# Cross-attention and routed feed-forward on one core: the second half of each ring load of first-layer weights issued from ScalarE's queue

## The chip, the cores and the metric

The kernel runs on one NeuronCore of a Trainium2 chip. The metric is the device time of one execution in microseconds (us), lower is better. Three runs of the kernel before gave 491.16, 488.94 and 491.3 us.

## What is computed

Two batches of 1024 tokens, each a row of 256 float32 values, go through cross-attention over 77 context rows and then through a mixture of eight experts of which each token uses two. Everything is float32 except small counting matrices.

```python
x = x + _L0_xattn_ref(_layernorm(x, axis=-1), ctx_1024, ...)      # 16 heads of 16
x = x + _L0_ffn_ref(_layernorm(x, axis=-1), gate_w, w1, b1, w2, b2)

# in _L0_ffn_ref: D = 256, F = 1024, E = 8, TOP_K = 2
gate_scores = softmax(xf @ gate_w)
topk_scores, topk_idx = top_k(gate_scores, 2)                      # then normalized to sum 1
h = gelu(einsum('td,edf->etf', xf, w1) + b1[:, None, :], approximate=False)
y = einsum('etf,efd->etd', h, w2) + b2[:, None, :]
out = sum over the two chosen experts of score * y
```

## The kernel before

**The two stages.** The first stage walks over 8 pairs of token tiles (2 x 128 tokens a pair) and does layer norm, attention, projection, the second layer norm and the gate. It writes the residual rows to `out_rows`, the normalized rows to `xn2_rows`, and scatters one entry (token number, score) for each token and chosen expert into `slot_table`, a table in DRAM with room for each expert (GpSimd, `scatter`, line 329, the indirect DMA on line 335: four of them for a pair, 128 entries of 8 bytes each). The second stage walks over 39 blocks of 128 slots that all belong to one expert. The stages overlap: the list of blocks is made in three parts (`ROUTED` and `LISTED`, lines 38 and 39), when the routing of pairs 0 to 3, 4 to 5 and 6 to 7 is known. Blocks 0 to 8 are written out one by one in the code (`UNROLLED` is 9) with the rest of the first stage between them; the later blocks run in hardware loops. So the scatters of pairs 5, 6 and 7 are issued while blocks 0 to 5 are under way.

**What one block does.** SyncE loads the 128 table entries (`table_load`, line 263, 1 KB). GpSimd copies the token numbers and gathers the 128 rows (`gather`, line 379). TensorE turns them (`xg_turn`, line 715), VectorE copies the result to `xgTs`. TensorE multiplies by the expert's first-layer weights in 16 matrix products (`up`, line 774; the matmul is line 784; the profile counts each float32 product as two passes, x32). ScalarE applies Gelu in two groups of four (`gelu`, line 531, the activation on line 536). TensorE multiplies by the second-layer weights, which stay on chip (`down`, line 790, the matmul on line 798). VectorE adds the bias and scales (`result`, line 1241), and GpSimd adds the rows to `out_rows` in DRAM by an accumulating indirect DMA (line 394). TensorE's order is up of block n+1, turn of block n+2, down of block n.

**The weight ring.** First-layer weights are 1 MB for each expert: 256 x 1024 float32, held as two halves of 128 rows of the contraction, the index `k`, 512 KB each. `w1b` has three places (`W1_RING`), and block n uses place n % 3. The load for block n+3 may start once block n has been through `up`; that is the semaphore `hT_done`, two counts for each block.

**SyncE's order.** All loads of weights and tables and the stores of the first stage's rows are issued by SyncE, in program order. `table_load` waits on SyncE until its 1 KB has landed (line 268), since the next wait counts on it. A weight load is issued only when the table load ahead of it in the program has landed:

```python
def w1_load(n, place):
    e = sp.value_load(meta[0:1, 0, bass.ds(n, 1)], min_val=0, max_val=EXPERTS - 1)
    sp.dma_start(w1b[:, place, :, :], w1_v[:, bass.ds(KD * e, KD), :]).then_inc(w1_in[place], 16)

def next_weights(n, place):
    sp.wait_ge(s["hT_done"], 2 * n + 2)
    settled(sp)
    w1_load(n + W1_RING, place)

def next_loads(n, place):
    table_load(n + TABLES_AHEAD)      # 6 ahead
    next_weights(n, place)
```

The sequence around the overlap (lines 285 to 308) is: table 0, weights 0, tables 1 and 2, rows of pair 5, weights 1, table 3, rows of pair 6, weights 2, tables 4 and 5, `next_loads(0)` (table 6, weights 3), rows of pair 7, `next_loads(1)` (table 7, weights 4), `next_loads(2)` (table 8, weights 5), a wait for the second part of the list, `next_loads(3)` (table 9, weights 6), and so on.

**ScalarE's order.** After the attention it runs `gelu(0)`, a copy of turned rows (`rows2_turned`, line 497), then `gelu(1)`, the gate's exponential (`gate_exp`, line 501), `gelu(2)` and so on up to block 8, and then a loop over blocks 9 to 38 (lines 540 to 559).

Of the kernel before, what the change touches and what calls it, by code (L numbers as in the profile page):

```python
# [16 lines left out]
EXPERTS, FF = 8, 1024  # L17
# [9 lines left out]
KD = D // P  # L27
# [4 lines left out]
BLOCKS = 2 * TOKENS // P + EXPERTS - 1  # L32
# [6 lines left out]
LISTED = tuple(4 * r - (EXPERTS - 1) for r in ROUTED[:-1]) + (BLOCKS,)  # L39
UNROLLED = LISTED[0]  # L40

BLOCK_STEPS = 2
W1_RING = 3
# [18 lines left out]
def xattn_moe_kernel(nc, x, ctx_in, c_first, q_w, k_w, wvT, c_rope, woT, out_b, gate_w, w1, b1, w2, b2,  # L62
# [5 lines left out]
    with ExitStack() as ctx:  # L68
        def sb(name, shape, dt=F32):
            return ctx.enter_context(nc.sbuf_tensor(name, shape, dt))  # L70

        def sem(name):
            return ctx.enter_context(nc.semaphore(name))
# [24 lines left out]
        w1b = sb("w1b", [P, W1_RING, KD, FF])  # L98
# [53 lines left out]
        meta = sb("meta", [1, 2, BLOCKS], I32)  # L152
# [15 lines left out]
            table_in idx_ready xgT_done xgTs_ready hT_done  # L168
            gelu_done y_done yb_ready block_steps y_ready added""".split()
        s = {n: sem(n) for n in names}  # L170
        w1_in = [sem(f"w1_in{n}") for n in range(W1_RING)]
        s_done, low_ready, exp_done = ([sem(f"{n}{third}") for third in range(len(THIRDS))]
                                       for n in ("s_done", "low_ready", "exp_done"))
        scattered = [sem(f"scattered{n}") for n in range(2)]
# [21 lines left out]
        def settled(eng):  # L196


            eng.sem_inc(s["paced"], 1)
# [3 lines left out]
                work(p, *part)  # L203

        w1_v = w1.rearrange("e (k p) f -> p (e k) f", p=P)
        block = ctx.enter_context(nc.Block(no_gpsimd_drain=True))

        @block.sync
        def _(sp):
# [47 lines left out]
                    xn2[:]).then_inc(xn2_stored[group_of(t)], 16)  # L257

            def w1_load(n, place):
                e = sp.value_load(meta[0:1, 0, bass.ds(n, 1)], min_val=0, max_val=EXPERTS - 1)  # L260
                sp.dma_start(w1b[:, place, :, :], w1_v[:, bass.ds(KD * e, KD), :]).then_inc(w1_in[place], 16)

            def table_load(n):
                start = sp.value_load(meta[0:1, 1, bass.ds(n, 1)], min_val=0, max_val=SLOTS - P)  # L264
# [6 lines left out]
            def next_weights(n, place):  # L271
                sp.wait_ge(s["hT_done"], 2 * n + 2)
                settled(sp)
                w1_load(n + W1_RING, place)

            def next_loads(n, place):
                table_load(n + TABLES_AHEAD)
                next_weights(n, place)
# [8 lines left out]
            listed(0)  # L287
            table_load(0)
            w1_load(0, 0)
            table_load(1)  # L290
            table_load(2)
            rows_store(PAIRS - 3)
            w1_load(1, 1)
            table_load(3)
            rows_store(PAIRS - 2)
# [13 lines left out]
            for n in range(BLOCKS - TABLES_AHEAD, BLOCKS - W1_RING):  # L309
                next_weights(n, n % W1_RING)  # L310
# [129 lines left out]
        def _(act):  # L440
            def bank_to(buf, bank):
                return nc.scalar.copy(buf[:].rearrange("p a b n -> p (a b n)"), bank[:])
# [54 lines left out]
            def rows2_turned(r):  # L497
                act.wait_ge(s["xn2T_done"], r + 1)
                bank_to(xn2Ts, tail_bank).then_inc(s["xn2Ts_ready"], 1)

            def gate_exp(r):
                act.wait_ge(s["lsub_ready"], r + 1)
                nc.scalar.activation(pg[:], lsub[:], ACT.Exp).then_inc(s["gexp_done"], 1)
# [27 lines left out]
            def gelu(n, place):  # L531
                e = act.value_load(meta[0:1, 0, bass.ds(n, 1)], min_val=0, max_val=EXPERTS - 1)
                for a in range(2):
                    act.wait_ge(s["hT_done"], 2 * n + a + 1)
                    for j in range(4 * a, 4 * a + 4):
                        last = nc.scalar.activation(hTs[:, place, j, :], hT_banks[a][:, (j % 4) * P:(j % 4 + 1) * P],  # L536
                                                    ACT.Gelu, bias=b1s[:, bass.ds(KF * e + j, 1)])
                    last.then_inc(s["gelu_done"], 1)

            act.wait_ge(s["meta_ready"], 1)  # L540
            act.wait_ge(s["b1_in"], 16)
            gelu(0, 0)
            rows2_turned(PAIRS - 2)
            for n in range(1, UNROLLED):
                if n >= W1_RING:
                    act.wait_ge(s["y_done"], n - W1_RING + 1)
                gelu(n, n % W1_RING)
                if n == 1:
                    gate_exp(PAIRS - 2)
                if n == 2:  # L550
                    rows2_turned(PAIRS - 1)
                if n == 3:
                    gate_exp(PAIRS - 1)
            act.wait_ge(s["meta_ready"], len(ROUTED))
            with act.Fori(UNROLLED // W1_RING, BLOCKS // W1_RING) as m:
                for place in range(W1_RING):
                    n = W1_RING * m + place
                    act.wait_ge(s["y_done"], n - W1_RING + 1)
                    gelu(n, place)

        @block.tensor
        def _(pe):
# [208 lines left out]
            def expert_of(n):  # L771
                return pe.value_load(meta[0:1, 0, bass.ds(n, 1)], min_val=0, max_val=EXPERTS - 1)

            def up(n, m, place):

                pe.wait_ge(w1_in[place], 16 * m + 16)
                pe.wait_ge(s["xgTs_ready"], n + 1)
                for j in range(KF):
                    if j % 4 == 0 and isinstance(n, int) and n == 0:
                        pe.wait_ge(exp_done[j // 4], 2 * PAIRS)  # L780
                    elif j % 4 == 0:
                        pe.wait_ge(s["gelu_done"], 2 * n + j // 4 - 1)
                    for k in range(KD):
                        last = mm(hT_banks[j // 4][:, (j % 4) * P:(j % 4 + 1) * P],  # L784
                                  w1b[:, place, k, j * P:(j + 1) * P], xgTs[:, k, :],
                                  start=k == 0, stop=k == KD - 1)
                    if j % 4 == 3:
                        last.then_inc(s["hT_done"], 1)
# [14 lines left out]
            def up_next(n):  # L803
                up(n, n // W1_RING, n % W1_RING)

            def blocks(m):
                for j in range(W1_RING):
                    n = W1_RING * m + j
                    e = expert_of(n)
                    up(n + 1, m + (j + 1) // W1_RING, (j + 1) % W1_RING)  # L810
                    xg_turn(m + (j + 2) // W1_RING, (j + 2) % W1_RING)
                    down(n, j, e)
# [30 lines left out]
            for n in range(BLOCKS - W1_RING, BLOCKS):  # L843
                e = expert_of(n)
                if n + 1 < BLOCKS:
                    up(n + 1, (n + 1) // W1_RING, (n + 1) % W1_RING)
                if n + 2 < BLOCKS:
                    xg_turn((n + 2) // W1_RING, (n + 2) % W1_RING)
                down(n, n % W1_RING, e)
# [506 lines left out]
```

## Time and profile before

| what | value |
|---|---|
| median of three runs | 491.16 us (488.94 to 491.3) |
| the profiled execution's own time | 492.77 us |
| its span, first to last instruction | 491.0 us |
| mean granted TensorE clock | 0.97 of full speed |
| TensorE busy | 450.1 us, 92% |
| VectorE, ScalarE, GpSimd busy | 44%, 41%, 34% |
| SyncE's hardware queue q1 | 59.48 MB |
| ScalarE's hardware queue q10 | 0.79 MB |

The profiled execution is 1.6 us above the median of the runs, and its time is 1.8 us above its span. Times in the profile are us from the start of the span; PE is TensorE's matmul, DVE is VectorE, ACT is ScalarE, POOL is GpSimd. SPq and ACTq are the instruction streams that issue DMAs on SyncE and ScalarE. "Idle before" says how long an engine waited and what released it.

### The profile page before, as it was taken

How to read it: one execution, taken by the hardware profiler on the slowest of the kernel's cores; microseconds unless marked ns; L12 is line 12 of the kernel's file. 1: busy time of each engine (PE TensorE's matmuls, PEld its weight loads, DVE VectorE, ACT ScalarE, POOL GpSimd, SP SyncE). 2: the span in 40 equal slices, each digit the busy share in tenths (PEclk: the TensorE clock that was granted, in tenths of full speed). 3: DMA queues.
4: the chain of work that ended last, by engine and by line, in shares of the span. 5: the costliest groups of instructions: out<-in, count | busy, mean ns of one | idle time of the engine just before them, and what ended most of it. 6: DMA issues, size and time to landing. Idle time of an engine off the chain costs nothing.

```text
span 491.0 us, 10416 instructions
## 1 busy us (share of the span) xinstructions
PE 450.1 (92%) x2991; PEld 407.3 (83%) x2992; DVE 213.9 (44%) x796; ACT 203.7 (41%) x694; POOL 167.4 (34%) x185
## 2 busy tenths in 40 slices
PE   7679899999999868878989999999999999999994
PEld 6459788878787857778979999999999999999993
DVE  4877989999999630551311211112112121121111
ACT  3247676776685632432313323322322332332330
POOL 5021013252431351451734334333433433433122
PEclk9879999999999996988999999999999999999999
DMA  8308970301200644555767676567666667667411
GB/s 280 86 9 268 348 297 14 45 22 23 44 25 0 99 151 140 135 140 160 139 142 205 203 209 168 178 192 214 201 205 180 165 190 203 154 182 208 108 23 22
DMA packets 45237, 70.91 MB, mean 144 GB/s; under 512 B 12411, under 2 KB 33685, under 8 KB 45045
## 3 DMA queue, kind: packets, MB, share of 16 engines
q1 hardware_dynamic: 35877, 59.48, 39.7%
q0 software_dynamic: 8512, 10.26, 12.1%
q10 hardware_dynamic: 816, 0.79, 0.5%
q8 instruction: 15, 0.25, 0.3%
q14 instruction: 17, 0.14, 0.1%
HBM read 60.74 MB, written 10.80 MB: 146 GB/s over the span
## 4 chain that ended last, share of the span: by engine, by line
PE 57%; DVE 17%; DMA 15%; SPq 4%; issue 4%; ACT 1%; POOL 0%; DVEq 0%; POOLq 0%
PE bank L784 23%; PE bank L798 23%; DMA table<-slot_table 11%; PE bank L614 3%; PE bank L638 3%; PE bank L652 2%; DVE low L982 2%; DMA w1b<-in 2%; PE bank L718 1%; PE bank L646 1%; DVE xn L875 1%; SPq L264 1%; DVE bst L864 1%; DMA xall<-in 1%; PE bank L626 1%
## 5 line engine op out<-in xcount | busy, mean ns | idle before, releaser
L784 PEld LDWEIGHTS bank<-xgTs,w1b 128*128 128x128 f32 x1248 | 150.9, 199 | 17.9 <-DMA w1b<-in 16.2
L784 PE MATMUL bank<-xgTs,w1b 128*128 128x128 f32 x1248 | 152.3, 282 | 14.5 <-DMA w1b<-in 14.5
L536 ACT ACTIVATE hTs<-bank,b1s 128x128 f32<-128x128 f32 x312 | 88.5, 369 | 177.4 <-PE bank L784 177.3
L798 PE MATMUL bank<-w2s,hTs 128*128 x624 | 141.2, 379 | 0.7 <-DVE yb L1244 0.7
L798 PEld LDWEIGHTS bank<-w2s,hTs 128*128 128x128 f32 x624 | 115.6, 190 | 15.2 <-issue 1.1
L394 POOL DMA_INDIRECT out<-ys,sidx x39 | 62.0, 1590 | 131.3 <-DVE gs L1252 106.6
L1244 DVE TENSOR_TENSOR yb<-bank,b2s 128x256 f32<-128x256 f32 x39 | 16.6, 425 | 119.5 <-PE bank L798 118.3
L481 ACT ACTIVATE probs<-bank,low 128x77 f32<-128x77 f32 x256 | 59.7, 347 | 4.5 <-DVE low L982 4.1
L1236 DVE COPY xgTs<-bank 128x256 f32<-128x256 f32 x39 | 16.5, 424 | 91.7 <-PE bank L718 91.5
L385 POOL DMA_INDIRECT xg<-xn_rows,gidx x39 | 39.3, 1007 | 32.1 <-POOL gidx L382 32.1
L614 PE MATMUL bank<-kz,qTs 128*128 128x308 f32 (+2 forms) x128 | 43.1, 448 | 3.7 <-ACT probs L481 3.0
L638 PE MATMUL bank<-vpack,pTs 128*128 128x136 f32 (+1 forms) x320 | 43.0, 285 | 0.9 <-ACT pTs L490 0.9
L638 PEld LDWEIGHTS bank<-vpack,pTs 128*128 128x128 f32 (+1 forms) x320 | 40.7, 194 | 2.8 <-ACT pTs L490 1.5
L335 POOL DMA_INDIRECT slot_table<-entry,slots x32 | 31.6, 987 | 32.0 <-DVE slots L1117 20.9
L318 POOL TENSOR_TENSOR bst<-bst,power 128x2 f32<-128x2 f32 x16 | 11.3, 706 | 75.5 <-DVE bst L869 72.4
L982 DVE TENSOR_REDUCE low<-bank 128x6 f32<-128x462 f32 (+1 forms) x48 | 27.7, 576 | 2.5 <-PE bank L614 2.5
L490 ACT COPY pTs<-bank 128x384 f32<-128x384 f32 x64 | 24.4, 443 | 3.9 <-PE bank L626 3.6
L614 PEld LDWEIGHTS bank<-kz,qTs 128*128 128x128 f32 x128 | 20.2, 198 | 6.1 <-ACT probs L481 4.0
L626 PE MATMUL bank<-early,probs 128*128 128x128 f32 (+1 forms) x160 | 22.8, 273 | 0.4 <-issue 0.4
L626 PEld LDWEIGHTS bank<-early,probs 128*128 128x128 f32 (+1 forms) x160 | 18.2, 139 | 4.0 <-issue 4.0
L382 POOL COPY gidx<-table 128x1 int32 (+1 forms) x39 | 9.1, 234 | 36.1 <-DMA table<-slot_table 15.1
L875 DVE TENSOR_SCALAR xn<-xall,bst 128x256 f32<-128x256 f32 x32 | 12.8, 441 | 16.5 <-PE bank L646 11.5
(136 smaller groups left out, 382.0 us busy)
## 6 DMA issues: line engine op xcount, KB each, us to landing
w1b<-in SPq DMA_DIRECT2D x39, 1024.0 KB, 5.9
w2s<-in SPq DMA_DIRECT2D x8, 1024.0 KB, 12.5
out<-xall SPq DMA_DIRECT2D x8, 256.0 KB, 7.5
xn_rows<-xn SPq DMA_DIRECT2D x8, 256.0 KB, 5.5
xall<-in SPq DMA_DIRECT2D x1, 1536.0 KB, 10.1
b2s<-in SPq DMA_DIRECT2D x1, 1024.0 KB, 11.3
w1b<-in ACTq DMA_DIRECT2D x3, 256.0 KB, 4.6
table<-slot_table SPq DMA_DIRECT2D x39, 1.0 KB
```

The lines of the kernel that those rows point to most:

```text
L335: nc.gpsimd.indirect_dma_start(slot_table, bass.IndirectOffsetOnAxis(ap=slots[:, r % 2, j, k:k + 1], axis=0), entry[:, r % 2, j, k, :], No ...
L385: nc.gpsimd.indirect_dma_start(xg[:, place, :], None, xn2_rows, bass.IndirectOffsetOnAxis(ap=gidx[:, place:place + 1], axis=0)).then_inc(g ...
L394: nc.gpsimd.indirect_dma_start(out_rows, bass.IndirectOffsetOnAxis(ap=sidx[:, place:place + 1], axis=0), ys[:, place, :], None, compute_op ...
L481: last = nc.scalar.activation(probs[:, j, h // HPC, h % HPC * KEYS:(h % HPC + 1) * KEYS], score_banks[third][:, (h - lo) * KEYS:(h - lo + ...
L490: nc.scalar.copy(pTs[:, c, first:last, :].rearrange("p n q -> p (n q)"), turn_banks[part][:, 0:(last - first) * P]).then_inc(s["pTs_ready" ...
L536: last = nc.scalar.activation(hTs[:, place, j, :], hT_banks[a][:, (j % 4) * P:(j % 4 + 1) * P], ACT.Gelu, bias=b1s[:, bass.ds(KF * e + j, 1)])
L614: last = mm(score_banks[third][:, at:at + (hi - lo) * KEYS], qTs[:, lo // HPC, j * P:(j + 1) * P], kz[p // PAIRS_B][:, lo:hi, :].rearrange ...
L626: done = nc.tensor.transpose(turn_banks[part][0:hi - lo, (n - first) * P:(n - first + 1) * P], probs[:, j, c, lo:hi], ident)
L638: last = mm(o_bank[:, group * c:group * (c + 1)], pTs[0:hi - lo, c, n, :], vpack[b][0:hi - lo, c, n, :], start=n == 0, stop=n == len(PACKS ...
L784: last = mm(hT_banks[j // 4][:, (j % 4) * P:(j % 4 + 1) * P], w1b[:, place, k, j * P:(j + 1) * P], xgTs[:, k, :], start=k == 0, stop=k == ...
L798: last = mm(y_bank[:, 0:D], hTs[:, place, j, :], w2s[:, bass.ds(KF * e + j, 1), :].rearrange("p a d -> p (a d)"), start=j == 0, stop=j == ...
L982: v.tensor_reduce(low[:, j, lo:hi], score_banks[third][:, 0:(hi - lo) * KEYS].rearrange("p (h n) -> p h n", n=KEYS), AX.X, ALU.min).then_i ...
```

## The change

Each 1 MB load becomes two loads of 512 KB, one for each half `k`, each with its own semaphore for each place. For blocks 0, 1 and 2 SyncE issues both. From block 3 on SyncE issues half 0 where it issued the whole load, and ScalarE issues half 1 in its own queue, right after the Gelu of block n. For this ScalarE reads the expert's number for block n+3 into a register, so it waits for the second part of the list ahead of the Gelu of block 6. ScalarE's loop ends three blocks earlier, and the last three Gelus are written out. TensorE waits for both halves before `up`.

```diff
--- before.py
+++ after.py
@@ -168,7 +168,7 @@
             table_in idx_ready xgT_done xgTs_ready hT_done
             gelu_done y_done yb_ready block_steps y_ready added""".split()
         s = {n: sem(n) for n in names}
-        w1_in = [sem(f"w1_in{n}") for n in range(W1_RING)]
+        w1_in = [[sem(f"w1_in{k}{n}") for n in range(W1_RING)] for k in range(KD)]
         s_done, low_ready, exp_done = ([sem(f"{n}{third}") for third in range(len(THIRDS))]
                                        for n in ("s_done", "low_ready", "exp_done"))
         scattered = [sem(f"scattered{n}") for n in range(2)]
@@ -203,6 +203,11 @@
                 work(p, *part)
 
         w1_v = w1.rearrange("e (k p) f -> p (e k) f", p=P)
+
+        def half_load(eng, n, place, k):
+            e = eng.value_load(meta[0:1, 0, bass.ds(n, 1)], min_val=0, max_val=EXPERTS - 1)
+            eng.dma_start(w1b[:, place, k:k + 1, :], w1_v[:, bass.ds(KD * e + k, 1), :]).then_inc(w1_in[k][place], 16)
+
         block = ctx.enter_context(nc.Block(no_gpsimd_drain=True))
 
         @block.sync
@@ -257,8 +262,8 @@
                     xn2[:]).then_inc(xn2_stored[group_of(t)], 16)
 
             def w1_load(n, place):
-                e = sp.value_load(meta[0:1, 0, bass.ds(n, 1)], min_val=0, max_val=EXPERTS - 1)
-                sp.dma_start(w1b[:, place, :, :], w1_v[:, bass.ds(KD * e, KD), :]).then_inc(w1_in[place], 16)
+                for k in range(KD):
+                    half_load(sp, n, place, k)
 
             def table_load(n):
                 start = sp.value_load(meta[0:1, 1, bass.ds(n, 1)], min_val=0, max_val=SLOTS - P)
@@ -271,7 +276,7 @@
             def next_weights(n, place):
                 sp.wait_ge(s["hT_done"], 2 * n + 2)
                 settled(sp)
-                w1_load(n + W1_RING, place)
+                half_load(sp, n + W1_RING, place, 0)
 
             def next_loads(n, place):
                 table_load(n + TABLES_AHEAD)
@@ -540,11 +545,15 @@
             act.wait_ge(s["meta_ready"], 1)
             act.wait_ge(s["b1_in"], 16)
             gelu(0, 0)
+            half_load(act, W1_RING, 0, 1)
             rows2_turned(PAIRS - 2)
             for n in range(1, UNROLLED):
                 if n >= W1_RING:
                     act.wait_ge(s["y_done"], n - W1_RING + 1)
+                if n + W1_RING == LISTED[0]:
+                    act.wait_ge(s["meta_ready"], 2)
                 gelu(n, n % W1_RING)
+                half_load(act, n + W1_RING, n % W1_RING, 1)
                 if n == 1:
                     gate_exp(PAIRS - 2)
                 if n == 2:
@@ -552,11 +561,15 @@
                 if n == 3:
                     gate_exp(PAIRS - 1)
             act.wait_ge(s["meta_ready"], len(ROUTED))
-            with act.Fori(UNROLLED // W1_RING, BLOCKS // W1_RING) as m:
+            with act.Fori(UNROLLED // W1_RING, BLOCKS // W1_RING - 1) as m:
                 for place in range(W1_RING):
                     n = W1_RING * m + place
                     act.wait_ge(s["y_done"], n - W1_RING + 1)
                     gelu(n, place)
+                    half_load(act, n + W1_RING, place, 1)
+            for n in range(BLOCKS - W1_RING, BLOCKS):
+                act.wait_ge(s["y_done"], n - W1_RING + 1)
+                gelu(n, n % W1_RING)
 
         @block.tensor
         def _(pe):
@@ -773,7 +786,8 @@
 
             def up(n, m, place):
 
-                pe.wait_ge(w1_in[place], 16 * m + 16)
+                for k in range(KD):
+                    pe.wait_ge(w1_in[k][place], 16 * m + 16)
                 pe.wait_ge(s["xgTs_ready"], n + 1)
                 for j in range(KF):
                     if j % 4 == 0 and isinstance(n, int) and n == 0:
```

## Rows read from the trace of the kernel before

**Rows 1.** Page, costliest groups: the first product and the Gelu, with the idle time before.

```profile
L784 PE MATMUL bank<-xgTs,w1b 128*128 128x128 f32 x1248 | 152.3, 282 | 14.5 <-DMA w1b<-in 14.5
...
L536 ACT ACTIVATE hTs<-bank,b1s 128x128 f32<-128x128 f32 x312 | 88.5, 369 | 177.4 <-PE bank L784 177.3
```

**Rows 2.** Chain that ended last (start, us, what): first product of blocks 9 and 38.

```profile
263.02 3.57 PE bank L784 x32
...
473.12 3.57 PE bank L784 x32
```

**Rows 3.** Windows: busy time of each engine, granted clock, DMA share, GB/s.

```profile
core 0: us, PE busy (x) PEld busy (x) DVE busy (x) ACT busy (x) POOL busy (x), PEclk, DMA share, GB/s
...
204.00:208.00 4.00, 1.99 (x14) 1.45 (x13) 1.39 (x8) 0.59 (x1) 0.95 (x1) 1.00 0.96 287
208.00:212.00 4.00, 3.57 (x20) 3.57 (x21) 2.46 (x20) 0.10 (x1) 1.60 (x1) 0.66 0.53 167
...
300.00:400.00 100.00, 100.00 (x692) 94.31 (x691) 18.00 (x68) 31.92 (x112) 38.96 (x42) 1.00 0.65 190
```

**Rows 4.** Timeline of PE, 174 to 256 us: products, idle before in brackets.

```profile
186.49 6.54 PE L784 MATMUL bank<-xgTs,w1b 128*128 128x128 f32 x32 [6.62 <-DMA w1b<-in]
...
205.73 0.63 PE L646 MATMUL bank<-early,xn 128*128 128x128 f32 x4 [0.36 <-DVE pos L1097]
208.43 5.47 PE L784 MATMUL bank<-xgTs,w1b 128*128 128x128 f32 x32 [2.07 <-DMA w1b<-in]
...
214.80 3.62 PE L798 MATMUL bank<-w2s,hTs 128*128 x16
222.25 5.47 PE L784 MATMUL bank<-xgTs,w1b 128*128 128x128 f32 x32 [3.84 <-DMA w1b<-in]
...
231.40 3.73 PE L784 MATMUL bank<-xgTs,w1b 128*128 128x128 f32 x32
...
247.97 3.84 PE L784 MATMUL bank<-xgTs,w1b 128*128 128x128 f32 x32 [1.92 <-DMA w1b<-in]
```

**Rows 5.** Timeline of SP's queue: weight loads of blocks 1, 3, 4, 5 and 7.

```profile
176.80 0.39 SPq L261 DMA_DIRECT2D w1b<-in  x1
...
202.21 0.40 SPq L261 DMA_DIRECT2D w1b<-in  x1
...
211.84 0.40 SPq L261 DMA_DIRECT2D w1b<-in  x1
...
223.42 0.38 SPq L261 DMA_DIRECT2D w1b<-in  x1
...
237.30 0.39 SPq L261 DMA_DIRECT2D w1b<-in  x1
```

**Rows 6.** Chain that ended last, 150 to 256 us: table loads; a weight issue's first step.

```profile
197.11 1.72 DMA table<-slot_table
...
204.43 6.53 DMA table<-slot_table
...
211.11 0.27 SPq L260
...
213.30 9.06 DMA table<-slot_table
...
224.66 4.08 DMA table<-slot_table
```

**Rows 7.** Waits of SP's queue, longest in total (us, times, longest).

```profile
SPq L199 <- DMA table<-slot_table: 166.5, 38, 10.5
```

**Rows 8.** Timeline of POOL: first scatter of pair 6 and of pair 7.

```profile
212.05 0.98 POOL L335 DMA_INDIRECT slot_table<-entry,slots  x1 [0.30 <-issue]
...
235.38 0.98 POOL L335 DMA_INDIRECT slot_table<-entry,slots  x1 [0.30 <-PE bank L718]
```

**Rows 9.** DMA issues: count, KB each, median us to landing.

```profile
w1b<-in SPq DMA_DIRECT2D x39, 1024.0 KB, 5.9
...
slot_table<-entry,slots POOLq DMA_INDIRECT x32, 7.3
```

**Rows 10.** Timeline of ACT: Gelu of block 0.

```profile
177.55 2.17 ACT L536 ACTIVATE hTs<-bank,b1s 128x128 f32<-128x128 f32 x8
```

## The prediction

> **What bounds the kernel now.** I read the costliest groups first. The first product has 14.5 us of idle time before it, all of it put down to the weight load, and the Gelu has 177 us of idle time, waiting for TensorE [rows 1]: ScalarE has room, TensorE is the bound, and the weight loads are what holds it up. Next, where. In the chain that ended last, the first products of blocks 9 and 38 start at 263.02 and 473.12 us, 29 blocks apart, so a block takes 7.245 us [rows 2]; between 300 and 400 us TensorE is busy for all of it at full clock [rows 3]. In that part, nearly half the span, nothing about loads can be won. The waits lie before 256 us: TensorE's timeline shows 6.62 us ahead of block 1, 2.07 ahead of block 3, 3.84 ahead of block 4, 1.92 ahead of block 7, in sum 14.45, so all 14.5 [rows 4]. Behind three of them the product itself is slower, 6.54, 5.47 and 5.47 us against 3.73 for block 5 [rows 4], and the granted clock of 208 to 212 us is 0.66 [rows 3], a mix of the two levels (2.4 and 1.2 GHz). After the 1.92 us wait it was 3.84: that one cost no clock.
>
> Why are the loads late? Block 0 had been through the first product by 178 us, as its Gelu runs from 177.55 [rows 10], yet weights 3 are issued at 202.21 [rows 5]. What SyncE does meanwhile is wait: 166.5 us in all in 38 waits for the 1 KB table loads [rows 7]. A table load takes 1.72 us with nothing ahead of it, 4.08 behind a weight load, 6.53 behind a weight load and the rows of pair 7, 9.06 behind a weight load with four scatters about [rows 6, 8]. So the chain is: weights, then a table queued behind them, then the next weights. Its steps from 202.21 to 237.30 us [rows 5] are what TensorE runs into.
>
> **The change, part by part.**
>
> Removed from SyncE's queue: 512 KB of each load from block 3 on. The window 204 to 208 us moves 287 GB/s at a DMA share of 0.96 [rows 3]; at that rate 512 KB (524 KB in thousands) take 1.8 us. A table load behind a half then takes 4.08 - 1.8 = 2.3 us at best and 4.08 at worst, where ScalarE's half is moved in the same window; I take 2.7, nearer the best, as ScalarE issues 2 us after `hT_done` and SyncE runs behind it. A half lands after 6.22 - 1.8 = 4.4 us (208.43 - 202.21 for the whole load of block 3) [rows 4, 5]; the bounds are 1.72 + 1.8 = 3.5 and the median of a whole, 5.9 [rows 6, 9].
>
> Added on SyncE: a second register load and issue for blocks 0, 1 and 2. From the start of the register load to the end of the issue one takes 211.11 to 212.24, 1.1 us [rows 5, 6]. Two stand before block 1's last bytes: 0 (landing is set by the scatters of pair 5 anyway) to 2.2 us. I take 1.0. Block 1's wait, the largest, is thus not shortened but lengthened; the third, with weights 2, has cover, since block 2 doesn't wait now.
>
> Added on ScalarE: register load and issue, 1.1 us a block by the same rows, ahead of the next Gelu. The cover is the idle time, 177.3 / 39 = 4.5 us a block [rows 1]. What queues behind it in the overlap are the turned-row copies and the gate's exponentials, at most 1.1 us later; VectorE works on the routing there and I cost it at 0. Without cover it would be 1.1 us once. The new wait for the list's second part, ahead of Gelu 6, is at 0: table 9, which SyncE issues behind the same wait, leaves at 224.66 [rows 6], and Gelu 6 comes with the product of block 6, after 231.4. The last Gelus outside the loop: 0. One more semaphore wait a block on TensorE is at 0: the two that stand ahead of the product now leave it busy for 100.00 of 100 us [rows 3].
>
> Moved: block 3's second half leaves at about 181 us, after Gelu 0 ends at 179.7 [rows 10], block 4's at about 198, block 5's at about 205. By then SyncE's half is the only late one.
>
> Now the waits in order, in times of the profiled execution.
> - Block 3. TensorE is ready at 206.36 [rows 4], plus 1.0 from block 1 is 207.4. SyncE's half goes out at 203.2 and lands at 207.6. Start 207.6, not 208.43. The idle time ahead of it falls from 2.07 to 0.2 us, so I take the product at full clock: 3.8 for 5.47. Ahead by 2.5 us at its end (bounds: -1 and 2.8).
> - Block 4. The work between ends at 218.42 now [rows 4], 215.9 then. Table 7 is 1.8 us sooner for the half ahead of it, less the 1.0: SyncE's half goes out at about 211.1. It lands at 215.5 if the scatters of pair 6, from 212.05 on [rows 8], don't hold it, and at 221.5 if they hold it as they held the whole load, 222.25 - 211.84 = 10.4 us [rows 4, 5]. A scatter takes 7.3 us to land [rows 9], so most of the half is through before them: I take 6.3, to 217.4. Start 4.85 us sooner, and with an idle time of 1.5 us, below the 1.92 that cost no clock, 1.6 us back in the product. Ahead by 6.5.
> - Block 5. TensorE is there at 224.9. Table 8, out at 212.3, takes 9.06 - 1.8 = 7.3 us beside the scatters, weights follow at 220.7 and land at 225.1. Ahead by 6.3.
> - Blocks 6 and 7. The scatters of pair 7 now fall near 226 us and lengthen one table load again: weights 7 leave near 236 and land near 240.5, TensorE is there at 239.6. Start 240.6 instead of 247.97: ahead by 7.3.
> - Block 8 onward: weights before TensorE; the pace of 7.245 us holds, and what is ahead stays.
>
> Sum: 492.77 - 7.3 = 485.5 us for the profiled execution. It stands 1.6 us above the median; from the median it is 491.16 - 7.3 = 483.9, and I give **484.0 us**. What is late next is SyncE's table chain still, then TensorE.
>
> **A rule against it.** The trace has a table load of 1 KB at 4.08 us behind a weight load and at 1.72 alone [rows 6], so order within a queue costs something. The Trainium skill, DMA: Bandwidth & Descriptors, section Rules for kernel authors, says that spreading DMAs over the issuing engines brings no bandwidth, as all run on the same 16 DMA engines; by it only issue time is saved, and the sum would be about 0. No run here shows yet which holds.
>
> **The rivals.**
> 1. *Shared engines, no change.* ScalarE's half moves in the window in which SyncE's table waits, and takes from it what the shorter queue gave: table loads stay at 4.08 to 9.06 us, and the halves land with the whole's 5.9. For it: a DMA share of 0.96 at 204 to 208 us [rows 3]. Against it: halves 3 and 4 leave 20 and 13 us before SyncE's, in other windows. Left are the 1.0 us and something back at block 3: 491 to 492, 491.5. Chance 0.12. The page's rule is this case.
> 2. *The scatters hold the half.* Block 4 starts at 221.5, and the tables 8 and 10 take their 9 to 10 us. Gained: 2.5 at block 3, then what SyncE's chain is shorter by where nothing is held, 1 to 2 us: gain 3 to 4.5, 487.4. For it: a 10.4 us landing and the 1.92 us before block 7, both beside scatters [rows 4, 5, 8]. The Trainium skill (same page, section Queues, rings and completion order) says a completion lands only after every earlier write of that DMA engine, across queues; that speaks for this case, and no row shows single writes. Chance 0.20.
> 3. *Nothing waits after block 1.* From 207.4 TensorE needs 3.8 + 0.8 + 0.2 + 3.5 to block 4, 7.5 to block 5, 3 x 7.245 to block 8: 244.9, against 255.5. Gain 10.6, 480.6. It needs each held table to be half as long. Chance 0.07.
> 4. *Slower: block 1.* Two more issues on SyncE (2.2 us) and block 3's second half, out at 181 us while block 1's weights are in flight (1.8 us), push block 1 by 4.0 us, from 186.49 to 190.5, and table 3, rows 6 and weights 2 with it. If block 4 is held until 222 as in rival 2 the rest gives back nothing: 495.2. It decides from the point where block 1 starts after 189 us and block 3 no sooner than 208.43. For it: SyncE is on the chain there, and pair 5's scatters are in flight. Against: weights 1 waited for scatters more than for bytes. Chance 0.06.
>
> That the change does nothing at all is ruled out: half of 36 loads leave in another queue, earlier.
>
> **How the numbers follow.** Forecast (gain 5 to 9) 0.55, rivals 0.12, 0.20, 0.07, 0.06. A measurement of this kernel can tell about 0.5% from no change, 2.5 us. Faster by more: the forecast, rival 3, and nine tenths of rival 2, 0.80. Within: rival 1 and the rest of rival 2, 0.14. Slower: rival 4, 0.06. The range reaches from rival 3 to beyond rival 2, 480.5 to 489.5; left out are rivals 1 and 4, 0.18.
>
> **What would show each step.** In the profile after: weights from ScalarE's queue x36 of 512 KB, near 181, 198 and 205 us; SyncE's waits for tables well below 166.5 us; a whole of 2.7 us for a table load outside the scatters; the idle time before the first product at 8 to 10 us, nearly all ahead of block 1, and 7.245 us a block from block 9 on; two slow products fewer. Wrong: block 1 later than 189 us; table loads still above 4 us with ScalarE's half in flight; block 4 at 221 us or later; a longer period of the later blocks, if Gelu or the gather comes late.

## The result, and the profile after

The changed kernel takes 489.33 us (median of 17 runs, 485.16 to 497.5), the kernel before 491.3 us (17 runs, 488.94 to 496.0). The ratio is 0.994, interval 0.9917 to 0.9964: about 2.9 us faster, not the 7.3 us of the forecast. The ratio and its interval leave out the executions in the slower of two states, so it is not quite the quotient of the two medians, which lie 2.0 us apart.

The idle time ahead of the first product fell from 14.5 to 11.5 us. The page after, the groups that answer to [rows 1], and the two sizes of weight load that answer to [rows 9]:

```profile
L798 PE MATMUL bank<-xgTs,w1b 128*128 128x128 f32 x1248 | 151.2, 281 | 11.5 <-DMA w1b<-in 11.5
L541 ACT ACTIVATE hTs<-bank,b1s 128x128 f32<-128x128 f32 x312 | 88.9, 369 | 171.7 <-PE bank L798 171.3
...
w1b<-in SPq DMA_DIRECT2D x42, 512.0 KB, 4.4
w1b<-in ACTq DMA_DIRECT2D x36, 512.0 KB
```

Timeline of PE after, first products of blocks 1 to 4 and 8 (answers to [rows 4]):

```profile
184.61 3.81 PE L798 MATMUL bank<-xgTs,w1b 128*128 128x128 f32 x32 [2.82 <-DMA w1b<-in]
...
198.42 6.10 PE L798 MATMUL bank<-xgTs,w1b 128*128 128x128 f32 x32 [5.09 <-DMA w1b<-in]
...
209.13 3.84 PE L798 MATMUL bank<-xgTs,w1b 128*128 128x128 f32 x32
...
221.04 6.72 PE L798 MATMUL bank<-xgTs,w1b 128*128 128x128 f32 x32 [3.54 <-DMA w1b<-in]
...
253.17 3.73 PE L798 MATMUL bank<-xgTs,w1b 128*128 128x128 f32 x32
```

Wait and product together, before against after: block 1 took 13.16 us and takes 6.63, block 2 took 3.82 (no wait) and takes 11.19, block 3 took 7.54 and takes 3.84, block 4 took 9.31 and takes 10.26, block 7's 1.92 us of wait are gone. In TensorE's time, more than half of what blocks 1, 3 and 7 gain is given back at block 2, which did not wait before. But TensorE waits 3.54 us ahead of block 4 all the same, so block 4's start is set by SyncE's half and not by block 2. Behind the waits of blocks 2 and 4 the products are slow, 6.10 and 6.72 us; from 198 to 204 us the granted clock is 0.56, where it was 1.00 before. Block 8 starts at 253.17 instead of 255.51 us, and the later blocks keep their pace.

SP's queue after, issues of the weight halves of blocks 3, 4 and 5 (answers to [rows 5]):

```profile
205.03 0.34 SPq L209 DMA_DIRECT2D w1b<-in  x1
...
213.99 0.37 SPq L209 DMA_DIRECT2D w1b<-in  x1
...
223.69 0.34 SPq L209 DMA_DIRECT2D w1b<-in  x1
```

Table load 4 in the chain of the kernel before, 150 to 256 us:

```profile
191.78 4.53 DMA table<-slot_table
```

The chain after, 150 to 256 us: table loads 4 and 7, and what released block 4 (answers to [rows 6]); and the waits of SP's queue (answers to [rows 7]):

```profile
191.66 7.48 DMA table<-slot_table
...
208.37 4.74 DMA table<-slot_table
...
213.99 7.00 DMA w1b<-in
```

```profile
SPq L199 <- DMA table<-slot_table: 168.0, 39, 7.9
```

SyncE's halves leave no earlier than its whole loads did (202.21, 211.84, 223.42) [rows 5], and its waits for tables are 168.0 us against 166.5 [rows 7]. Table load 4, which stands behind weights 2 in both kernels, takes 7.48 us against 4.53; table load 7, behind SyncE's half and the rows of pair 7, takes 4.74 against 6.53. Block 4's half of the bytes takes 7.0 us to land. ScalarE's halves, in the timeline of ACT after, those of blocks 3, 4 and 5:

```profile
181.05 0.37 ACTq L209 DMA_DIRECT2D w1b<-in  x1
...
191.30 0.37 ACTq L209 DMA_DIRECT2D w1b<-in  x1
...
205.70 0.35 ACTq L209 DMA_DIRECT2D w1b<-in  x1
```

Set beside SyncE's: block 4's half leaves at 191.30, just as SyncE has issued block 2's two halves (two issues in 1.93 us from 188.97) behind the rows of pair 6; block 5's leaves at 205.70, 0.7 us behind SyncE's half of block 3.

### The profile page after: what moved, and what is told of

Read it like the earlier page. It is cut to its first block, busy times and chain, and to the rows that moved or that the text cites. A ratio compares the mean times of both kernels' runs of the same rounds, so it can differ in the third digit from the quotient of the medians.

```text
span 488.4 us, 10706 instructions
## 1 busy us (share of the span) xinstructions
PE 447.6 (92%) x2991; PEld 405.3 (83%) x2992; DVE 214.0 (44%) x796; ACT 204.2 (42%) x694; POOL 167.2 (34%) x185
## 3 DMA queue, kind: packets, MB, share of 16 engines
q0 software_dynamic: 8512, 10.26, 13.3%
## 4 chain that ended last, share of the span: by engine, by line
PE 61%; DVE 19%; DMA 10%; issue 4%; SPq 4%; ACT 1%; POOL 0%; DVEq 0%; POOLq 0%
PE bank L798 26%; PE bank L812 25%; DMA table<-slot_table 7%; DVE low L996 3%; PE bank L665 2%; PE bank L651 2%; PE bank L627 2%; PE bank L731 2%; DMA w1b<-in 1%; PE bank L659 1%; DVE xn L889 1%; DVE bst L878 1%; DMA xall<-in 1%; SPq L269 1%; DVE qc L923 1%
## 5 line engine op out<-in xcount | busy, mean ns | idle before, releaser
L798 PE MATMUL bank<-xgTs,w1b 128*128 128x128 f32 x1248 | 151.2, 281 | 11.5 <-DMA w1b<-in 11.5
L651 PEld LDWEIGHTS bank<-vpack,pTs 128*128 128x128 f32 (+1 forms) x320 | 39.6, 190 | 2.7 <-ACT pTs L495 1.5
L323 POOL TENSOR_TENSOR bst<-bst,power 128x2 f32<-128x2 f32 x16 | 11.3, 707 | 76.2 <-DVE bst L883 67.9
L889 DVE TENSOR_SCALAR xn<-xall,bst 128x256 f32<-128x256 f32 x32 | 12.8, 442 | 15.8 <-DMA xn_rows<-xn 14.9
```

Of the source, the lines that this page charges most:

```text
L651: last = mm(o_bank[:, group * c:group * (c + 1)], pTs[0:hi - lo, c, n, :], vpack[b][0:hi - lo, c, n, :], start=n == 0, stop=n == len(PACKS ...
```

## The experiments

Two theories. **A**: ScalarE's halves for blocks that are needed much later ride beside the loads that TensorE needs next, and the scatters hold block 4's half anyway. **B**: the wait ahead of block 2 is chance, and the time hangs on SyncE's order alone. Runs 5, 6 and 9 leave work out and do not compute the right result. Ratios are against the kernel before on the same chip; lines that share a letter shared a chip and its runs of before.

| run | median us | ratio | interval | idle ahead of first product, us |
|---|---|---|---|---|
| 1, changed kernel again (a) | 489.2 | 0.9932 | 0.9899 to 0.9966 | 12.4 |
| 2, split, SyncE issues both (a) | 495.35 | 1.0069 | 1.0033 to 1.0105 | 13.7 |
| 3, whole load from ScalarE (a) | 479.12 | 0.9729 | 0.968 to 0.9778 | 6.8 |
| 4, halves to block 11 only (a) | 489.98 | 0.9969 | 0.9931 to 1.0007 | 8.2 |
| 5, before, no scatters 6, 7 (b) | 483.95 | 0.9892 | 0.9853 to 0.9931 | 6.9 |
| 6, changed, no scatters 6, 7 (b) | 484.8 | 0.9869 | 0.9819 to 0.9919 | 8.0 |
| 7, block 4's half later (b) | 490.2 | 0.9983 | 0.9947 to 1.0018 | 10.9 |
| 8, whole loads for 0 to 2 (c) | 486.93 | 0.9915 | 0.9881 to 0.995 | 11.8 |
| 9, ScalarE's half dropped (c) | 482.82 | 0.9828 | 0.9772 to 0.9883 | 6.9 |
| 10, blocks 1, 2 from ScalarE (c) | 485.31 | 0.9852 | 0.9807 to 0.9898 | 11.3 |
| 11, both halves from ScalarE (d) | 483.3 | 0.9849 | 0.9797 to 0.9901 | 8.5 |
| 12, block 2 from ScalarE (d) | 479.76 | 0.9783 | 0.9736 to 0.983 | 4.1 |

The idle time is of one profiled execution each and scatters more than the time does.

**Run 1, the changed kernel again.** No edit.

> The changed kernel once more, as the yardstick on this chip. Both theories: 0.990 to 0.997 of the kernel before. Theory A (ScalarE's early halves take the DMA engines from SyncE's late loads, and scatters still hold block 4's half): a wait of 2 us or more ahead of block 2 or 3, and 3 to 4 us ahead of block 4. Theory B (the wait ahead of block 2 in the profile after was chance): no wait ahead of block 2.

The ratio is as in the first measurement. Its profile has the waits in other places: 4.45 us ahead of block 1, 2.58 ahead of block 2, 3.29 ahead of block 3 and 1.20 ahead of block 4. Block 2 waits again, and block 4 less than theory A said.

**Run 2, the split alone.**

```diff
-                half_load(sp, n + W1_RING, place, 0)
+                w1_load(n + W1_RING, place)          # both halves, and none on ScalarE
```

> Two halves of 512 KB for every block, both issued by SyncE, ScalarE issues none. It prices the split by itself. SyncE gains 1.15 us of issue for each block in a chain of which four steps lie ahead of block 4. If SyncE's chain is what TensorE waits for (both theories): 1.004 to 1.012 of before, 493 to 497 us, waits ahead of blocks 3 and 4 longer by 1 to 3 us. If the scatters alone set them: 1.000 to 1.003.

1.0069: the split by itself costs some 3.4 us. SyncE's timeline shows the price, 1.49 us from the first issue to the end of the second, of which the second register load and issue are 1.1:

```profile
213.36 1.49 SPq L209 DMA_DIRECT2D w1b<-in  x2
```

Its table waits are 137.7 us in sum, less than before, although the kernel is slower: the second issue takes time in which SyncE would otherwise have waited. The sum of those waits is no measure of how late SyncE is. Block 2 does not wait here. Block 3 waits 3.31 us, as expected, but block 4 only 0.65, against the expectation, and block 6 waits 2.77; the profile names no releaser for these three. Taking the second half off SyncE is then worth 1.0069 to 0.9932, some 1.4%, and half of that only pays back what the split cost.

**Run 3, the whole load from ScalarE.**

```diff
             def next_weights(n, place):
-                sp.wait_ge(s["hT_done"], 2 * n + 2)
-                settled(sp)
-                half_load(sp, n + W1_RING, place, 0)
+                pass
...
                 gelu(n, n % W1_RING)
-                half_load(act, n + W1_RING, n % W1_RING, 1)
+                whole_load(act, n + W1_RING, n % W1_RING)   # 1 MB, one semaphore
```

> The whole 1 MB load from block 3 on is issued by ScalarE after its Gelu, SyncE issues only blocks 0, 1, 2 and the tables. Theory A: no wait from block 3 on, but blocks 1 and 2 wait longer, as 1 MB and not 512 KB rides beside their loads: 484 to 487 us, waits ahead of blocks 1 and 2 of 8 to 13 us in sum. Theory B: no cost ahead of block 2, 480 to 483 us. If order within SyncE's queue does not matter to the tables: SyncE's waits for tables stay near 167 us; if it does, they fall below 120 us.

0.9729, 13 us faster than before and better than either theory said. PE's timeline of this run, blocks 1 to 4:

```profile
185.21 3.84 PE L798 MATMUL bank<-xgTs,w1b 128*128 128x128 f32 x32 [3.50 <-DMA w1b<-in]
...
196.83 5.46 PE L798 MATMUL bank<-xgTs,w1b 128*128 128x128 f32 x32 [2.88 <-DMA w1b<-in]
...
206.88 3.74 PE L798 MATMUL bank<-xgTs,w1b 128*128 128x128 f32 x32
...
214.97 3.73 PE L798 MATMUL bank<-xgTs,w1b 128*128 128x128 f32 x32
```

From block 3 on nothing waits, though the same bytes move and block 2 does wait, as theory A has it; the waits of blocks 1 and 2 are 6.4 us in sum, less than its 8 to 13. Block 3's load leaves at 180.96 and block 4's at 192.15 us, not at 202 and 212. SyncE's waits for tables are 137.9 us in this run, between the two values expected.

**Run 4, ScalarE's halves up to block 11 only**, later ones whole from SyncE.

```diff
-                half_load(sp, n + W1_RING, place, 0)
+                if isinstance(n, int) and n < UNROLLED:
+                    half_load(sp, n + W1_RING, place, 0)
+                else:
+                    whole_load(sp, n + W1_RING, place)
```

> ScalarE issues the second half for blocks 3 to 11 only; from block 12 on SyncE issues the whole 1 MB as before. Both theories: as the changed kernel within 0.3%, since from block 9 on TensorE waits for no load. If part of the loss came from the later blocks (ScalarE or the gather late): faster than the changed kernel by over 0.3%.

0.9969 beside 0.9932, intervals that overlap: no sign that the later blocks lose anything. Whether they gain a little stays open.

**Runs 5 and 6, without the scatters of pairs 6 and 7**, in the kernel before and in the changed one.

```diff
+                if r >= PAIRS - 2:
+                    return
...
-                    sp.wait_ge(scattered[n], 32 * ROUTED[k])
+                    sp.wait_ge(scattered[n], 32 * min(ROUTED[k], PAIRS - 2))
```

> The kernel before without the eight scatters of pairs 6 and 7: their tokens' table entries are left at the padding, so the second stage works on padding rows for them, with the same number of blocks. If the scatters hold the loads of blocks 4 and 7 (theory A): the 3.84 us ahead of block 4 and 1.92 ahead of block 7 fall below 1 us, and the time falls by 5 to 8 us, to 0.984 to 0.990. If the table chain alone sets them: by less than 2 us.

> The changed kernel without the same eight scatters. If they are what ate the gain of the change at block 4 (theory A): no wait ahead of block 4, 482 to 485 us, below the kernel before without them by 1 to 3 us only. If the gain was lost ahead of block 2: the wait ahead of block 2 stays.

The scatters cost the kernel before 1.1%, and its blocks 4 and 7 no longer wait. The change gives it no measurable gain then: 0.9869 beside 0.9892, the medians the other way round. The intervals leave room for the 0.6% that it gained with the scatters, but not for the 1.5% of the forecast. So the scatters do not explain by themselves why the change gained little. In run 6 block 4 does not wait, and block 2 waits 4.88 us; the second line of the expectation held. SyncE issues block 4's half at 215.29 us there and the product starts at 218.69, so without scatters the half lands within 3.4 us, where it took 7.0 with them.

**Run 7, block 4's half after Gelu 2**, with block 5's.

```diff
-                half_load(act, n + W1_RING, n % W1_RING, 1)
+                if n == 2:
+                    half_load(act, 1 + W1_RING, 1, 1)
+                if n != 1:
+                    half_load(act, n + W1_RING, n % W1_RING, 1)
```

> The changed kernel, with block 4's second half issued after Gelu 2 and not after Gelu 1, so that it is not in flight beside block 2's load. Theory A: the wait ahead of block 2 (5.09 us in the profile after) falls by 1 to 3 us, the time by 1 to 2 us against the changed kernel. Theory B: no change within 0.3%.

PE's timeline of this run, blocks 2 and 3:

```profile
196.30 3.81 PE L801 MATMUL bank<-xgTs,w1b 128*128 128x128 f32 x32 [0.73 <-issue]
...
210.51 6.76 PE L801 MATMUL bank<-xgTs,w1b 128*128 128x128 f32 x32 [5.66 <-DMA w1b<-in]
```

The three table loads behind weights 2 are also quicker than in the changed kernel: 9.28 us from the first to the end of the last issue, against 11.13. The wait put to weights ahead of block 2 is gone (0.73 us stay, for which the profile names no releaser), and one of 5.66 us stands ahead of block 3, whose half SyncE issued at 202.30, between ScalarE's two from 201.59 on. The time did not fall (0.9983), against theory A's second claim; its interval overlaps run 1's. In this profile the moved half only falls on the next load.

**Run 8, one issue each for blocks 0 to 2.**

```diff
             def w1_load(n, place):
-                for k in range(KD):
-                    half_load(sp, n, place, k)
+                whole_load(sp, n, place)
```

> The changed kernel, with blocks 0, 1 and 2 loaded by one 1 MB issue each as before, so that SyncE's three extra issues are gone. If they are what the change pays (split by SyncE alone cost 1.0069): 0.985 to 0.990, 2 to 4 us below the changed kernel. If they hide behind transfers, as taken at 1.0 us: within 0.3% of the changed kernel (0.9932).

0.9915 beside 0.9932 in another comparison. That is 0.8 us, as the second line has it and near the 1.0 us taken; the intervals are too wide to exclude 3 us.

**Run 9, ScalarE's half not loaded.**

```diff
-            half_load(act, W1_RING, 0, 1)          # and the two others
...
-                    pe.wait_ge(w1_in[k][place], 16 * m + 16)
+                pe.wait_ge(w1_in[0][place], 16 * m + 16)
+                pe.wait_ge(w1_in[1][place], 16)
```

> The changed kernel without ScalarE's halves: from block 3 on the second half of the weights is not loaded at all, and the product goes over the old one. SyncE's queue holds exactly what it holds in the changed kernel. If ScalarE's halves in flight are what keeps SyncE's half at 5 to 7 us and its table waits at 161 to 168 us: table waits of 90 to 125 us, a half landed in 3.5 to 4.4 us, no wait ahead of blocks 5 to 8, and 483 to 486 us (0.982 to 0.989). If the issue order alone sets it: table waits above 150 us and 488 to 490 us.

Waits of SP's queue in this run, and table loads 4 and 7 of the chain:

```profile
SPq L199 <- DMA table<-slot_table: 119.7, 39, 8.4
SPq L199 <- PE bank L795: 57.7, 25, 6.1
```

```profile
188.49 5.04 DMA table<-slot_table
...
202.26 4.11 DMA table<-slot_table
```

SyncE's program is that of the changed kernel to the instruction. The ratio is 0.9828, against 0.9915 in run 8 on the same chip and 0.9932 in run 1, and ScalarE's issues are no rival for that gain, as run 3 has all 36 of them and is faster still. Table load 4 takes 5.04 us, not 7.48 (7.67 in run 1), and block 2 does not wait. Block 3's half leaves at 199.42 and block 4's at 207.26; 2.4 us of that is an earlier start, as the first table load left at 156.70 and not at 159.06. So ScalarE's halves in flight do hold up SyncE's chain. The sum of the table waits, which falls to 119.7 from 161.0 (run 1) and 168.0 us (after), does not show it: from 204 to 256 us it is 32.7 against 32.4 after, and nearly all the difference lies between 262 and 430 us (58.1 against 103.9), where TensorE waits for no load. Most of the 25 waits for TensorE lie there too: SyncE has caught up in the loops, where nothing is to be gained. Table load 7 takes 4.11 us, with no half of ScalarE's about. The median of SyncE's halves to landing is 4.1 us, 4.4 after and 5.3 in run 1. Small waits stay ahead of blocks 3, 4 and 5 (0.22, 1.26 and 0.87 us), the last against the expectation.

**Run 10, blocks 1 and 2 from ScalarE too**, ahead of Gelu 0.

```diff
-            w1_load(1, 1)
-            w1_load(2, 2)
...
+            whole_load(act, 1, 1)
+            whole_load(act, 2, 2)
             gelu(0, 0)
```

> The whole load on ScalarE as in the third run, and blocks 1 and 2 from ScalarE too, ahead of its first Gelu. If what is left in the third run is only that SyncE reaches the loads of blocks 1 and 2 behind its tables and row stores: the wait ahead of block 2 goes, the one ahead of block 1 stays at 3 to 6 us since three loads are queued at 176 us with four scatters about, 473 to 477 us (0.962 to 0.970). If the 16 DMA engines are the limit there: 478 to 482 us.

0.9852, slower than run 3; both numbers of the expectation were missed. PE's timeline and the chain of this run:

```profile
192.14 5.93 PE L798 MATMUL bank<-xgTs,w1b 128*128 128x128 f32 x32 [11.28 <-DVE xgTs L1250]
```

```profile
176.47 13.87 DMA xn_rows<-xn
```

Block 1 waits 11.28 us, not for weights but for its turned rows: the store of pair 5's rows, 256 KB, took 13.87 us beside 2 MB issued at 176.14 us, a third megabyte at 181.05 and the four scatters of pair 5 from 178.35, and VectorE's next step waits for it. Which of these holds it up the run does not separate.

**Run 11, both halves from ScalarE**, split as in the changed kernel.

```diff
+            def both_loads(n, place):
+                for k in range(KD):
+                    half_load(act, n, place, k)
```

> Both halves from block 3 on are issued by ScalarE, each 512 KB, with the three split loads of SyncE as in the changed kernel. The only thing that moves against the changed kernel is half 0, out of SyncE's order. If the place of half 0 in SyncE's order is what keeps the change small: 0.970 to 0.980, close to the third run (0.9729), no wait from block 3 on. If sharing the 16 DMA engines is: no better than 0.990.

0.9849, between the two values expected. Nothing waits from block 3 on, so half 0's place in SyncE's order is what kept those waits. But block 2 waits 4.57 us and the ratio is well above run 3's: two halves are not one whole. The 1.2% between the two runs (separate comparisons, intervals apart) is put to the split on both queues together, the only edit between them.

**Run 12, block 2 from ScalarE after Gelu 0**, otherwise run 3.

```diff
-            w1_load(2, 2)
...
             gelu(0, 0)
+            whole_load(act, 2, 2)
```

> As the third run, and block 2's whole load from ScalarE too, after Gelu 0. If block 2's wait in the third run (2.88 us and a product of 5.46 us) is only SyncE's order: it goes, and block 1's wait grows by 0 to 2 us; 0.964 to 0.972. If a load ahead of its need holds up the table and the gather, as with blocks 1 and 2 (0.9852): 0.975 to 0.985, with the wait ahead of block 1 or 2 put to the gathered rows.

0.9783, no better than run 3 (0.9729, intervals overlap). The time is that of the second value expected, but the waits are not: no wait is put to gathered rows. Block 1 waits 3.01 us for its weights and its product is slow at 6.77; ahead of block 2 stand 1.12 us for which the profile names no releaser. Run 3 stays the best.

## Why the forecast was too large

**The bound and the place** were right. All that the change moved lies before 256 us; the later blocks keep their pace (PE is busy for 100.00 of 100 us from 300 to 400 us in the kernel after too). That the range held the time, 489.33 with 489.5 as its end, is luck: the gain came to less than half of what was forecast.

**The step that failed** is the overlap, the sentences under Moved: block 4's half leaves ScalarE "at about 198", and "By then SyncE's half is the only late one". It left at 191.30 us, 0.4 us behind weights 2 and just ahead of table load 4, and the sum charged nothing for that company. What the profile after shows instead, beside the forecast:

| | forecast | after |
|---|---|---|
| table load 4, us | as before, 4.53 | 7.48 |
| block 2, wait and product, us | 0 and 3.82 | 5.09 and 6.10 |
| SyncE's half of block 3 leaves at | 203.2 | 205.03 |
| SyncE's half of block 4 leaves at | 211.1 | 213.99 |
| block 4 starts at | 217.4 | 221.04 |
| block 4, product, us | 3.84 | 6.72 |

Block 4 starts 3.6 us late by the forecast and gets no clock back, 2.9 us more; 1.5 us of this come back, most of it because blocks 5 and 7 do not wait the 1.2 us that the forecast gave them. That leaves 5.0 us at block 8, where 7.3 had been forecast and 2.3 are left. At block 6 the kernel after is no further than the one before (238.68 against 238.64), though its block 0 had started 1.9 us later; the 2.3 us come from the wait ahead of block 7 that is gone.

Of the 2.9 us by which SyncE's half of block 4 is late, 1.8 stand already at block 3's: table load 4 took 2.95 us more, and it had left 1.1 us sooner than the forecast had it. Most of the rest is the register load ahead of table load 7 (1.52 us, 0.32 before, 1.09 and 1.03 in runs 1 and 9), whose cause is open.

The sizes of the other steps in SyncE's queue held: table load 7 was to be 1.8 us shorter than 6.53, and took 4.74 us; block 4's half was to land in 6.3 us beside the scatters, and took 7.0 (run 9: within 6.2, 207.26 to 213.44). The 2.7 us "outside the scatters" do not enter the sum.

**What shows the cause.** Run 9 takes ScalarE's halves away and leaves SyncE's queue as it is. Table load 4 is then 5.04 us, block 2 does not wait, and the kernel reaches 0.9828, a gain of 8.4 us, somewhat more than the sum of 7.3. That it is block 4's half in particular is argued from the profiles. Seven have a ScalarE load for block 4 issued within 3 us behind SyncE's weights 2 (after, runs 1, 3, 4, 6, 8, 11; in runs 10 and 12 block 2's load itself is ScalarE's); six of them wait for weights ahead of block 2, by 2.0 to 5.1 us, and need 9.5 to 12.8 us from the first to the end of the last issue of table loads 4 to 6. Run 4 is the exception: no wait, 7.6 us. Where no such load is near (before, runs 2, 5, 9) nothing waits there, and the three take 7.6 to 8.7 us. Run 7 moves that half; the wait goes to block 3 and the time does not fall. That fits bytes which hold up whatever load they fall beside, but it is one profile.

**Rival 1**, shared engines, had 0.12. It was set aside because the halves of blocks 3 and 4 leave 20 and 13 us earlier. They do, by 24 and 23 us, but the earlier window is not empty: from 192 to 198 us the DMA share is 0.86 after and 0.47 before. In kind this rival comes closest, though it had table load 7 unshortened, and that did shorten.

**Block 2 at no wait** was part of the same miss: the prediction has it that "the third, with weights 2, has cover". By an estimate the cover was 1.3 us, since weights 2 were issued at 190.62 before, land in the median after 5.9 us, and the product started at 197.79.

**Block 3** did not wait in the profile after, and its product took 3.84 us as forecast, but not for the reason given: block 2 brought TensorE there late, at 209.13 and not at 207.6, and so covered a half that left late. In run 1 block 3 waited 3.29 us. **Block 4** started at 221.04, where rival 2 had it (221.5). That is only in part rival 2's mechanism. The scatters do hold the half, 7.0 us against at most 3.4 in run 6, but the forecast had nearly all of that in; the late issue was not in it. Runs 5 and 6 put the scatters at 1.1% of the kernel before and some 0.6% of the changed one (0.9869 beside 0.9932, on two chips), and without them the change gains nothing that can be measured. **Block 1's** term, two issues at 1.0 us, agrees with run 8 within its interval; the profile after shows block 1 waiting less, 2.82 us, and run 1 4.45, so one execution says little here. **ScalarE's issues** cost nothing that shows, as forecast: run 4 against run 1, and run 3.

**The rule against it.** Runs 3, 9 and 11 show both sides. The bytes that share the engines do hold each other up (run 9). From 300 to 400 us, where TensorE sets the pace, the DMA share is 0.65 before and 0.64 in run 3, at 190 and 184 GB/s. The Trainium skill, DMA: Bandwidth & Descriptors, section Rules for kernel authors, has it that several issuing engines bring no bandwidth; the trace agrees as far as it goes, though a stretch that TensorE bounds does not test it. That only issue time is then saved does not follow here: run 3 gains 2.7% with the same bytes, because the load no longer stands behind a wait for a 1 KB table in SyncE's program (run 11, which moves half 0 alone out of that order, has no wait from block 3 on either). Where page and run differ, the run decides.

What stays open: how much of the remaining waits of blocks 1 and 2 is scatter and how much bytes; why run 4 escapes the wait of block 2; and why the split costs 1.2% between runs 3 and 11, of which the issues on SyncE explain only a part.

## What to carry to other kernels

When a load is late because its issuer waits for something else, move the whole load out of that order; TensorE waits for the later of two halves, and half a move keeps the old wait and adds an issue. A load sent ahead of its need is not free: look at what is in flight in the window where it now falls, and price the load that is needed next with that company. The sum of an issuer's waits over a whole kernel is no measure of its lateness; look at when its next load leaves, in the stage where somebody waits for it.

## What was not expected of the hardware

Beside 3 MB of weights and four scatters a 256 KB row store took 13.87 us to land (run 10), against a median of 5.5 us before. And SyncE's first table load, ahead of which the kernels do the same work, left between 156.38 and 163.01 us over the fourteen profiles, a scatter larger than the effect measured here; a single profile could not have told a gain of 3 us.
